# A wider PSUM ring in the tail, the last output blocks built by expert pairs, and new order tables, in an eight-core audio tower

### What does this kernel compute?

```python
h = tok(x)                        # sign(x) * sign(kernel), 3 taps, batch norm
h = h + attn0(layernorm(h))       # 8 heads, softmax
h = h + ffn0(layernorm(h))        # hidden 256, 8 experts, the argmax expert times its probability
h = h + attn1(layernorm(h))       # causal, relu(logits) / row count
h = h + ffn1(layernorm(h))        # the stage that ends the kernel:

def ffn1(f):                      # 6 experts of 3 layers, the 2 best mixed
    rh = relu(f @ router_w1 + router_b1)
    top_w, top_i = top_k(softmax(rh @ router_w2 + router_b2), 2)
    w = softmax(top_w)
    h1 = relu(einsum('bsd,edh->bseh', f, expert_w1) + expert_b1)
    h2 = relu(einsum('bseh,ehf->bsef', h1, expert_w2) + expert_b2)
    expert_out = einsum('bsef,efo->bseo', h2, expert_w3) + expert_b3
    return sum(take_along_axis(expert_out, top_i) * w)
```

### What was edited?

The banks of the general steps are assigned by a queue, `homes_of_steps`, in place of a count modulo three. The two banks of `m_pair` join its front once `max@3.15` stands behind in TensorE's list, and `s_bank[0]` once `scores@3.15` does; each is first used after its last reader is done. TensorE's sum of block 1 of the last sequence goes to `s_bank[1]` in place of `c_bank`. `o@3.0` to `o@3.3` are replaced by `ol@3.0` to `ol@3.2`: one step for each pair of experts, which does that pair's two products for all four blocks, each block in a bank of its own; the first also writes the four bias rows. A step waits for its own pair of `e2_t` alone. The five order tables are new throughout: among other things, `spread_heads@0` is two places earlier and `conv@1` ahead of `xt1@0` on TensorE, `heads_split@0.1` comes after `conv@1 moments1@1` on VectorE, and `warm@2.9` ahead of the last products is gone. The products in `warm` steps from `warm@2.18` on go from 53 to 61.

```diff
--- before.py
+++ after.py
...
@@ -92,84 +93,85 @@
...
-warm@0.27 xq@0 warm@0.2 spread_bn@0 conv@0 warm@0.4 turn_heads@0 warm@0.36 turn_head_peaks@0 warm@0.18 xq@1 warm@0.8
-spread_heads@0 warm@0.27 xt1@0 conv@1 warm@0.15 z@0.0 z@0.1 warm@0.2 z@0.2 warm@0.2 max@0.0 max@0.1 warm@1.9 z@0.3
-warm@1.8 max@0.2 warm@1.14 max@0.3 warm@1.14 max@0.4 turn_wo@0 warm@1.10 shift@0.0 xq@2 warm@1.8 max@0.5 fold_model@0
...
-sums@3.0 y@2.3 vo@3.1 e1@0.2 vo@3.2 xt4@1 vo@3.3 e2@0.0 e2@0.2 rh@1 e1@1.0 o@0.0 e1@1.1 o@0.1 rl@1 xt2@3 o@0.2 hid@3
-warm@2.18 e2@1.0 o@0.3 warm@2.6 gate@3 y@3.0 xt3@2 y@3.1 zl@2 y@3.2 y@3.3 vl@2 e1@1.2 lg@2.0 lg@2.1 lg@2.2 lg@2.3 e2@1.2 av@2
-warm@2.6 xt3@3 o@1.0 zl@3 vl@3 o@1.1 o@1.2 lg@3.0 xt4@2 lg@3.1 lg@3.2 rh@2 o@1.3 lg@3.3 rl@2 e1@2.0 e1@2.1 av@3 e1@2.2
-e2@2.0 e2@2.2 warm@2.14 o@2.0 xt4@3 o@2.1 rh@3 o@2.2 e1@3.0 e1@3.1 rl@3 e1@3.2 o@2.3 e2@3.0 e2@3.2 warm@2.9 o@3.0 o@3.1
-o@3.2 o@3.3 osum@3.1
...
+warm@0.27 xq@0 warm@0.2 spread_bn@0 conv@0 warm@0.4 turn_heads@0 warm@0.36 turn_head_peaks@0 warm@0.18 xq@1
+spread_heads@0 warm@0.7 conv@1 warm@0.20 xt1@0 warm@0.22 z@0.0 z@0.1 warm@0.14 max@0.0 max@0.1 warm@1.7 z@0.2 z@0.3
+warm@1.2 max@0.2 warm@1.14 max@0.3 warm@1.14 max@0.4 warm@1.20 xq@2 turn_wo@0 warm@1.4 max@0.5 shift@0.0 fold_model@0
...
+e1@0.1 vo@3.0 sums@3.0 vo@3.1 y@2.3 vo@3.2 vo@3.3 e1@0.2 xt4@1 e2@0.0 e2@0.2 rh@1 e1@1.0 o@0.0 rl@1 o@0.1 e1@1.1 xt2@3
+o@0.2 hid@3 o@0.3 e2@1.0 warm@2.30 gate@3 y@3.0 xt3@2 y@3.1 y@3.2 zl@2 y@3.3 e1@1.2 lg@2.0 lg@2.1 vl@2 lg@2.2 lg@2.3
+e2@1.2 warm@2.8 o@1.0 av@2 xt3@3 warm@2.7 zl@3 vl@3 o@1.1 o@1.2 lg@3.0 lg@3.1 lg@3.2 warm@2.4 xt4@2 o@1.3 rh@2 e1@2.0
+e1@2.1 lg@3.3 rl@2 e1@2.2 av@3 e2@2.0 e2@2.2 warm@2.12 o@2.0 o@2.1 o@2.2 xt4@3 o@2.3 rh@3 e1@3.0 e1@3.1 e1@3.2 rl@3
+e2@3.0 e2@3.2 ol@3.0 ol@3.1 ol@3.2 osum@3.1
...
-clear@0 signs@0 bn_pair@0 kernel_signs@0 heads_first@0 conv@0 moments1@0 heads_peak@0 centre1@0 heads_tops@0 parts1@0
-heads_split@0.0 heads_split@0.1 conv@1 moments1@1 max@0.0 max@0.1 max@0.2 max@0.3 max@0.4 wo_turned@0 centre1@1
...
-centre4@3 route_end@2 parts4@3 o@2.0 o@2.1 o@2.2 rl@3 o@2.3 route@3 route_end@3 o@3.0 o@3.1 o_last@3
...
+clear@0 signs@0 bn_pair@0 kernel_signs@0 heads_first@0 conv@0 moments1@0 heads_peak@0 heads_tops@0 centre1@0 parts1@0
+heads_split@0.0 conv@1 moments1@1 heads_split@0.1 max@0.0 max@0.1 max@0.2 max@0.3 max@0.4 centre1@1 wo_turned@0
...
+route_end@2 centre4@3 parts4@3 o@2.0 o@2.1 o@2.2 o@2.3 rl@3 route@3 route_end@3 o@3.0 o@3.1 o_last@3
...
-e2@2.0 e2@2.1 e2@2.2 xt4@3 rh@3 e1@3.0 e1@3.1 e1@3.2 router_exp@3 e2@3.0 e2@3.1 e2@3.2 second_exp@3 out@3.1 store_last@3
...
+e2@2.2 xt4@3 rh@3 e1@3.0 e1@3.1 e1@3.2 router_exp@3 e2@3.0 e2@3.1 e2@3.2 second_exp@3 out@3.1 store_last@3
...
@@ -187,13 +189,39 @@
 
 LAST = B - 1
 
-GENERAL = ("turn_wo", "fold_model", "turn_weight_peaks", "spread_weights", "xq", "conv", "xt1", "z", "shift", "sums", "vo", "xt2", "hid", "gate", "y", "xt3", "zl", "vl", "lg",
+GENERAL = ("ol", "turn_wo", "fold_model", "turn_weight_peaks", "spread_weights", "xq", "conv", "xt1", "z", "shift", "sums", "vo", "xt2", "hid", "gate", "y", "xt3", "zl", "vl", "lg",
            "av", "xt4", "rh", "rl", "e1", "e2", "o")
-BANK_STEPS = [(what, b, m) for what, b, k in steps_of(PE_STEPS) if what in GENERAL
-              for m in (range(HB) if what == "hid" else range(2) if what == "e2" and k == 0 else [k])]
-
-
 BLOCKS = PAIRS * NB
+
+
+def uses_of(what, b, k):
+
+    if what not in GENERAL:
+        return []
+    if what == "ol":
+        return [(what, b, n) for n in range(NB)] if k == 0 else []
+    many = range(HB) if what == "hid" else range(2) if what == "e2" and k == 0 else [k]
+    return [(what, b, m) for m in many]
+
+
+def homes_of_steps():
+
+    home, previous = {}, {}
+    waiting = deque((i, None) for i in range(G_BANKS))
+    for step in steps_of(PE_STEPS):
+        if step == ("max", LAST, BLOCKS - 1):
+            waiting.extendleft((G_BANKS + i, step) for i in range(2))
+        if step == ("scores", LAST, BLOCKS - 1):
+            waiting.appendleft((G_BANKS + 2, step))
+        for use in uses_of(*step):
+            home[use], previous[use] = waiting.popleft()
+            waiting.append((home[use], use))
+    return home, previous
+
+
+HOME, PREVIOUS = homes_of_steps()
+BANK_STEPS = []
+
 
 
 def last_scores(p):
@@ -548,7 +576,7 @@
             "xt2": rows2_in, "hid": hidden_in, "gate": gate_offsets, "y": experts0_in,
             "xt3": rows3_in, "zl": late_lo_in, "vl": values_in, "lg": logits_in, "av": late_contexts_in,
             "xt4": rows4_in, "rh": router_hidden_in, "rl": router_offsets, "e1": layer1_in, "e2": layer2_in,
-            "o": experts1_in}
+            "o": experts1_in, "ol": experts1_in, "max": max_ready, "scores": probs_ready}
 
         def max_banks(b, m):
 
@@ -559,7 +587,7 @@
             return shift_moved.sem, shift_moved.at(*shift_moved.back(b, p, 1))
 
         def bank(what, b, k=0):
-            return g_bank[BANK_STEPS.index((what, b, k)) % G_BANKS]
+            return (*g_bank, m_pair[:, 0, :], m_pair[:, 1, :], s_bank[0])[HOME[what, b, k]]
 
         def load_heads(eng, h):
 
@@ -997,7 +1025,7 @@
 
                 act.wait_ge(last_summed.sem, 1)
                 act.wait_ge(stored[b % 2].sem, stored[b % 2].at(b // 2 - 1, 1))
-                a.activation(out_sb[b % 2][:, k], c_bank[:, 0:D], ACT.Copy).then_inc(last_copied.sem, 1)
+                a.activation(out_sb[b % 2][:, k], s_bank[1][:, 0:D], ACT.Copy).then_inc(last_copied.sem, 1)
 
             def store_last(b, k):
 
@@ -1376,7 +1404,7 @@
                     out_ready.wait(dve, *divmod(b * NB + k - 2, NB))
                 if k == 0:
                     dve.wait_ge(route_ready.sem, route_ready.at(b))
-                v.tensor_tensor(o_tmp[k % 2][:], bank("o", b, k)[:, 0:E1 * D].rearrange("p (e d) -> p e d", e=E1),
+                v.tensor_tensor(o_tmp[k % 2][:], bank("ol" if b == LAST else "o", b, k)[:, 0:E1 * D].rearrange("p (e d) -> p e d", e=E1),
                                 over(r_gate[:, k, :, None], [P, E1, D]), ALU.mult).then_inc(experts1_in.sem, 1)
                 if (b, k) in ON_VECTOR and b != LAST:
                     if b >= 2:
@@ -1397,7 +1425,7 @@
 
                             dve.wait_ge(last_added[i].sem, e)
                         v.scalar_tensor_tensor(out=last_acc[:, i] if e < E1 - 1 else out_sb[b % 2][:, n],
-                                               in0=bank("o", b, n)[:, e * D:(e + 1) * D], scalar=r_gate[:, n, e:e + 1],
+                                               in0=bank("ol", b, n)[:, e * D:(e + 1) * D], scalar=r_gate[:, n, e:e + 1],
                                                in1=h3[b % 2][:, n] if e == 0 else last_acc[:, i],
                                                op0=ALU.mult, op1=ALU.add).then_inc(last_added[i].sem, 1)
 
@@ -1438,9 +1466,9 @@
 
             def bank_free(what, b, k=0):
 
-                at = BANK_STEPS.index((what, b, k)) - G_BANKS
-                if at >= 0:
-                    what_, b_, k_ = BANK_STEPS[at]
+                before = PREVIOUS[what, b, k]
+                if before:
+                    what_, b_, k_ = before
                     pe.wait_ge(READ_OUT[what_].sem, READ_OUT[what_].at(b_, k_))
                     if (what_, b_, k_) == ("shift", 0, 0):
                         pe.wait_ge(first_rows, 1)
@@ -1747,6 +1775,21 @@
                         last = product(bank("e2", b, p)[to, :], [(e2_w[rows_, p, cols_], e1_t[rows_, p, :])])
                 last.then_inc(layer2_ready.sem, len(both))
 
+            def third_layer_last(b, p):
+
+                if p == 0:
+                    for n in range(NB):
+                        bank_free("ol", b, n)
+                    for n in range(NB):
+                        t_.matmul(bank("ol", b, n)[:, 0:E1 * D], ones_rows[:], bias_rows[:, R_3:R_G], start=True, stop=False,
+                                  skip_group_check=True)
+                pe.wait_ge(layer2_in.sem, layer2_in.at(b, p))
+                for n in range(NB):
+                    last = product(bank("ol", b, n)[:, columns(p)], [(e2_t[:, p, columns(n)],
+                                                                     e3_crossed[:] if p == CROSSED else e3_w[:, p, :])], start=False)
+                    if p == EP - 1:
+                        last.then_inc(experts1_ready.sem, 1)
+
             def third_layer(b, k):
                 if k == 0:
                     pe.wait_ge(layer2_in.sem, layer2_in.at(b, EP - 1))
@@ -1763,17 +1806,17 @@
 
             def sum_last(b, k):
 
-                pe.wait_ge(contexts_in.sem, contexts_in.at(b, PAIRS - 1))
+                pe.wait_ge(probs_ready.sem, probs_ready.at(b, BLOCKS - 1))
                 pe.wait_ge(h3_ready.sem, h3_ready.at(b))
-                t_.matmul(c_bank[:, 0:D], id32[:], h3[b % 2][:, k], start=True, stop=False, skip_group_check=True)
+                t_.matmul(s_bank[1][:, 0:D], id32[:], h3[b % 2][:, k], start=True, stop=False, skip_group_check=True)
```

(53 more changed lines are left out.)

34 lines of the change are left out of this document (14 added, 20 removed).

### What did one profiled run look like?

How to read it: one execution, slowest core, us unless ns; L and a number is a source line. 1 busy time by engine, 2 the same in 40 slices (tenths; PEclk the granted TensorE clock), 3 DMA queues, 4 the chain that set the end, 5 groups by cost and what they waited for, 6 DMA issues and landing times.

```text
span 269.1 us, 5454 instructions; the slowest of 8 cores (267.2 to 269.1 us)
## 1 busy us (share of the span) xinstructions
PE 253.9 (94%) x1872; PEld 124.3 (46%) x1878; DVE 215.7 (80%) x555; ACT 153.3 (57%) x216; POOL 134.9 (50%) x258
## 2 busy tenths in 40 slices
...
DMA packets 12040, 10.37 MB, mean 39 GB/s; under 512 B 4398, under 2 KB 11246, under 8 KB 11886
## 3 DMA queue, kind: packets, MB, share of 16 engines
...
HBM read 3.12 MB, written 0.52 MB: 14 GB/s over the span
## 4 chain that ended last, share of the span: by engine, by line
PE 61%; DVE 20%; issue 6%; ACT 5%; POOL 5%; DMA 2%; SPq 1%; DVEq 0%; ACTq 0%
PE g_bank L1435 24%; PE c_bank L1628 18%; PE s_bank L1612 10%; PE m_bank L1435 5%; DVE shift L1219 3%; DMA x_in<-x 2%; DVE shift_wide L1219 2%; DVE part_sum L1247 2%; DVE ln_stats L1149 1%; ACT hid L939 1%; POOL ln_r L767 1%; POOL vo_tmp L791 1%; ACT probs L918 1%; ACT e_t L993 1%; ACT L939 1%
## 5 line engine op out<-in xcount | busy, mean ns | idle before, releaser
L918 ACT ACTIVATE probs<-s_bank,exp_scale 128x1024 f32<-128x1024 f32 x64 | 71.2, 1112 | 36.6 <-PE s_bank L1612 34.3
L1219 DVE TENSOR_REDUCE shift<-m_bank 128x2 f16<-128x1020 f32 x60 | 73.1, 1219 | 20.0 <-PE m_bank L1435 19.3
L1628 PE MATMUL c_bank<-probs,xn 128*64 128x512 f32 (+1 forms) x256 | 65.8, 617 | 0.0
L785 POOL TENSOR_TENSOR z_all<-z_whole,z_all 128x512 f16<-128x512 f32 x16 | 18.7, 1183 | 37.4 <-ACT z_whole L883 37.4
L791 POOL TENSOR_TENSOR y_tmp<-y_tmp 128x256 f32<-128x256 f32 x14 | 10.5, 748 | 40.0 <-DVE y_tmp L1294 39.9
L767 POOL TENSOR_TENSOR ln_r<-ln_var,minus_half 128x4 f32<-128x4 f32 x16 | 17.0, 1063 | 22.0 <-DVE ln_var L1154 21.9
L1628 PEld LDWEIGHTS c_bank<-probs,xn 128*64 128x64 f32 (+1 forms) x256 | 14.6, 136 | 28.3 <-issue 26.3
L1612 PE MATMUL s_bank<-q_both,k_twice 64*128 64x512 f16 x128 | 25.1, 388 | 0.5 <-ACT probs L918 0.3
L1612 PE MATMUL s_bank<-q_shift,k_one 64*128 64x512 f16 x128 | 24.8, 383 | 0.0
L1435 PE MATMUL m_bank<-k_twice,q_both 64*128 64x510 f16 x112 | 21.6, 381 | 0.4 <-DVE shift L1219 0.3
L845 ACT ACTIVATE xt<-g_bank 128x512 f16<-128x512 f16 (+1 forms) x16 | 11.2, 703 | 13.0 <-PE g_bank L1531 10.3
...
## 6 DMA issues: line engine op xcount, KB each, us to landing
...
```

Of the source, the lines that this page charges most:

```text
L785: g.tensor_tensor(z_all[:, k, 1, :], z_whole[k % 2][:], z_all[:, k, 0, :], ALU.subtract).then_inc(heads_lo_in.sem, 1)
L918: a.activation(probs[m % PROBS][:], s_pair[:], ACT.Exp, scale=exp_scale[:, of:of + 1]).then_inc(probs_ready.sem, 1)
L1219: v.tensor_reduce(to, max_banks(b, m)[:, :, 0:T], axis=AX, op=ALU.max, negate=True).then_inc(max_ready.sem, 1)
L1628: last = t_.matmul(c_bank[s * D:(s + 1) * D, :], xn1[b % 2][0:keys, j, :], probs[q % PROBS][0:keys, s, :], start=j == 0, stop=j == NB - 1, ...
```

### What were the times without the change?

| what | before |
|---|---|
| time, median of 3 runs | 270.71 us (270.65 to 270.94) |
| the profiled execution's own time | 270.79 us |
| span of the slowest core in it (of all cores) | 269.1 us (267.2 to 269.1) |
| TensorE busy | 253.9 us, 94% of the span |
| VectorE busy | 215.7 us, 80% |
| ScalarE busy | 153.3 us, 57% |
| GpSimd busy | 134.9 us, 50% |
| chain that ended last | TensorE 61%, VectorE 20%, issue 6%, ScalarE 5%, GpSimd 5% |

### What was expected?

TensorE was taken to bound the kernel down to the end of the attention, with gains only in the tail and at the end: 270.7 - 1.4 - 1.0 = 268.3 us, between 266.4 and 270.4.

### Faster or slower?

The edit saved 1.5% of the run time.

The changed kernel takes 266.54 us (266.28 to 266.67, 4 runs), beside 270.68 us before: 4.1 us less, a ratio of 0.985 (95% interval 0.984 to 0.986). The forecast was 268.3 us with a range of 266.4 to 270.4: the direction and the range hold, the size was forecast at little more than half.

The account below looks back on a forecast made before the run.

Parts of the forecast that it names:

- The ring of banks: Tail up to 260 us: six banks let TensorE run ahead, winning back about a quarter of 3.8 us of gaps, 1 us.
- The last blocks by pairs: End of the kernel: output blocks built by expert pairs let VectorE's last sums begin at about 263.3, not 264.69: 1.4 us.
- bias and the first two pairs are done while ScalarE still writes the third: Last output blocks: only two products of seven for four blocks remain after ScalarE's third write, which takes 0.69 us.
- The estimate for the third pair's own products: Last output blocks: the two products of seven left for four blocks take an estimated 1.0 us, done at about 262.1.
- The orders: Start and middle taken as even: spare products are rearranged, not removed; new orders where TensorE is full can gain little.
- The way to the slower side: Start: first maxima wait for the second head-weight split, attention starts about 3 us later, 271.7 us; slower overall had 0.08.

### Why was the prediction right in its direction and too small in its size?

**The main cause.** Of the 4.1 us, 2.7 came with the new order tables, for which nothing had been forecast: six banks and pairs under the old tables took 269.3 us, the same with the new tables 266.5 us. The banks and the pairs themselves gave 1.36 us of the time. On a core at full clock the shares are 2.1 us for banks and pairs and 1.9 us for the tables; the tables' larger share of the time comes from the slowest core, which under the old tables had also lost clock (about 0.6 us in the trace) and started late.

**The ring of banks: right, and about the right size.** The forecast was 1 us less, from waits for a bank in the tail. With the ring alone the kernel took 269.5 us beside 270.6, 1.1 us less; on a core at full clock 1.4 us. Before, four waits of TensorE in the tail, 2.4 us in all, were for a bank that ScalarE or VectorE still had to read. With six banks none of them is left; waits for data grew in their place, so that 1.4 us came of it. The Trainium skill, "PSUM — Partial Sum Buffer", section "Summary: rules for kernel authors", says to let matmuls write another bank than the one being read; this kernel does that throughout, and its traces show what the number of banks is worth.

**The last blocks by pairs: right in kind, twice too large.** The forecast was 1.4 us, by the step "bias and the first two pairs are done while ScalarE still writes the third". That step failed. TensorE was still at the second layer and the bias rows when the first pair was written, and came to it 0.8 us late (written at 256.00, taken up at 256.79). Then ScalarE writes a pair in 0.6 us (starts 255.31, 255.90, 256.47), but TensorE's eight products for it take 0.9 us (256.79, 257.68, 258.57), so TensorE started the third pair 1.4 us after it was written. From the start of ScalarE's third write the last sums began 0.87 us earlier than before. With the pairs alone, 0.9 us came off ahead of the last sums and 0.2 us was lost behind them on a core at full clock, and the kernel took 270.1 us beside 270.6, 0.55 us less. The estimate for the third pair's own products was right: 1.0 us was forecast, 0.9 us measured.

**The orders: taken as even, and wrong.** The forecast held that the new orders at the start and in the middle change little because TensorE is full there, and had no term for the tail's order. Three things are measured:

- In the attention, where TensorE is busy 59 of 60 us, the new order still took 0.7 us off (176.0 to 175.3 us from the first maxima to the last exponential). It isn't work left to the tail: between the first maxima and the last scores TensorE's list has the same steps in both, but for 8 spare products fewer and one step (`z@0.2`) more. On two cores with the same start, TensorE's busy time in this stretch fell from 173.5 to 173.1 us and its idle time from 2.6 to 2.3 us. The gain comes late: counted from the first maxima, the first exponential is 0.2 us later than before, the first one of the last sequence 0.45 us earlier. Which moves make it is open.
- The two halves of the order work together. With the six banks and the pairs, and against the old tables, the new order of the head alone was 0.2 us worse on a core at full clock, that of the tail alone 0.3 us better, both together 1.9 us better. With the new head over the old tail, the way from the last exponential to the last layer norm took 1.0 us more. Why the halves need each other was not traced.
- One group of moves is tied to its gain. TensorE waited for VectorE's split of the last layer norm with one output block of sequence 2 ahead of the wait and three behind it, on the path that sets the end. Two of the three were put ahead of the wait, which they fill, and the third right behind the turning of the rows. The last stage became 0.6 us shorter, of which 0.5 us is this wait, and the kernel took 268.8 us beside 269.3. The other moves weren't taken apart.

The new tail's order needs the ring. In it TensorE's gate logits of sequence 3 come three bank uses after an output block (o@0.3) that VectorE weighs only after those logits, so with three banks each would wait for the other. So the tables as they stand can't be had with three banks, and their gain has the ring as its condition. Whether a variant of them that fits three banks would gain as much was not tried.

**The clock: not in the forecast at all.** TensorE's granted clock has two levels, 2.4 and 1.2 GHz, and the time is that of the slowest core. With the ring alone TensorE was busy for 6.04 us of the 8 us from 226 us on (6.88 before), and on three of eight cores the clock fell there, to a mean of 0.83 in those 8 us on one of them, which cost that core 0.6 us. The new order has 61 spare products in the tail, against 53 before and 44 with ring and pairs under the old tables. Of the 32 cores in its four runs none had a mean clock of 0.994 or less, against 14 of 40 with the ring alone, 10 of 24 with ring and pairs, and 13 of 248 before. With 23 spare products taken out of the new kernel one wait grew from 0.74 to 1.41 us, one core's clock fell to a mean of 0.81 in the 8 us around it, and the kernel took 268.0 us: 1.5 us more, though the cores that kept their clock were as fast as with them. Not every fall stands in the tail: in the trace of ring and pairs three of the five cores concerned fell from 226 us on, the other two at about 190 us, in the attention, which cost them 1.7 us each. The Trainium skill, "TensorE: Matmul & The Clock Gate", section "HAM oscillation — how this bites in real kernels", tells of a kernel whose waits for DMA let the clock fall again and again. Here the waits were for VectorE, and none ahead of these falls was longer than 1.4 us.

**The way to the slower side** that was named, the second split of the head weights delaying the first maxima by 3 us, did not come: the mean start of the first maxima over the eight cores is 18.3 us in both kernels, and on a core at full clock the first exponential comes 9.2 us after it in place of 9.0. The 271.7 us given for it don't follow from its terms either: 3 us on top of the 268.3 us would be 271.3.

**Open.** Which moves make the 0.7 us in the attention, and the 0.4 us of the tail between the last exponential and the last layer norm (55.0 to 54.6 us), was not tested. More spare products under the old tables did not lower the median (269.7 us), so which mixture of order and spare products keeps the clock is shown only for the new order, where taking them out loses it. The 0.1 to 0.4 us more from the last sums to the end, seen in every trace with the pairs, has no shown cause; on the slowest cores it lies behind the end of VectorE's last sum (from 2.0 to 2.3 us). The latest start of the first maxima, which differs by up to 1.8 us between the cores of one trace and sets the slowest core as much as a fall of the clock does, was not looked into.
